# Projections spread over attention steps with a second input buffer, and middle-stage tables, first inputs and expert weights loaded at other times

## The chip, the cores and the metric

The kernel runs on one core of a Trainium2 chip. The metric is the time of one execution on the device in microseconds (us), median of several runs. The engines are TensorE (PE in the rows, its weight loads PEld), VectorE (DVE), ScalarE (ACT), GpSimd (POOL) and SyncE (SP), which here only issues transfers. A "DMA" is a transfer carried out by 16 DMA engines; SyncE's transfers form one queue, GpSimd's another.

## What is computed

Two transformer layers with the layer norm behind each sum, on x of shape (8, 512, 256):

```python
x = _layernorm(x + _L0_attn_ref(x, ...))   # softmax attention, 16 heads of 16, ALiBi bias
x = _layernorm(x + _L0_ffn_ref(x, ...))    # base + shared low rank + 6 routed low-rank experts, top 2
x = _layernorm(x + _L1_attn_ref(x, ...))   # linear attention, elu(q)+1, elu(k)+1, 16 heads
x = _layernorm(x + _L1_ffn_ref(x, ...))    # shared expert 256-512-256 and 8 routed ones, top 2, gelu
```

## The kernel before

The program has three phases, one after the other, each closed by a barrier of all engines: attention, middle, experts.

**Attention** goes over the 8 batches (batch 0 unrolled, 1 to 6 a loop, 7 unrolled). A batch is worked in four quads of heads, q = 0 to 3, and each quad in eight units, u = 0 to 7; "(q, u)" is such a place. In a unit TensorE writes the scores of one key tile and half of the queries (L435; on four units of quad 0 with bias products, L442 and L447), ScalarE takes the exponential (L556), and after every second unit TensorE multiplies the probabilities with v (L419, "pv"). The softmax's row maxima are made two quads ahead: two 128x512 products per unit (L457) go to a ring of three PSUM banks, `ps_ring`, which VectorE empties with a max-reduce (L600). The same ring carries the projections: the table `JOBS` says behind which unit TensorE computes the query-key projections of the next batch (four "qk" jobs of six 128x512 products, from x split in two parts, `xhi` and `xlo`), the value projections ("v", 16 matmuls, L401; half 1 is of the current batch, half 0 of the next), and the transposes of the maxima ("mt", L405). `X_SPLIT` says where ScalarE makes `xhi` (L512); GpSimd makes `xlo` (L322). `SPLITS` says after which `bend` (L354, which multiplies the diagonal blocks of the probabilities) GpSimd splits a finished projection into `qkhi` and `qklo` (L332, L334). VectorE's `add_bv` (L581) writes v and first waits until the pv products that read the old v are done.

SyncE copies the split projections inside SBUF to stacked operands: 4 transfers per half batch for the maxima (`max_stack_loads`, `qm` and `km`), 12 for the scores (`stack_loads`, `qs` and `ks`), 128 KB each, and 8 KB of negated maxima per quad (`mrow_load`, `qs<-mneg`), without which the quad's first scores don't start. It works through them in the order of `row` (L275 to L303). The x of the next batch is loaded there too (`x_load`, L243), after both v halves that read the old one.

**Middle** is a software pipeline over the batches with four stages: step i does stage A (output projection of batch i), B (feed-forward of batch i-1), C (linear attention of i-2) and D (routing of i-3). SyncE's `load(b)` brings five transfers: attention output twice, the inverse denominators twice, and x. GpSimd multiplies the first two (`yT`, L952) and adds the bias to x (`xb_A`, L942), TensorE multiplies (`out`, L982), VectorE sums and normalises. The block begins with load(0), 15 transfers of weights and biases, and the loads are followed in step 1 by GpSimd's `loads_behind` (L947): 9.5 MB of expert weights.

**Experts** routes the tokens by indirect transfers and runs the shared and the routed experts tile by tile.

Of the kernel before, what the change touches and what calls it, by code (L numbers as in the profile page):

```python
# [60 lines left out]
def attention_phase(nc, ctx, block_ctx, a, ident, o_dram, rec_dram, slots_dram, zero_done):  # L61
# [153 lines left out]
    def _(sp):  # L215
# [26 lines left out]
        def x_load(b):  # L242
            sp.dma_start(xT[:, :, :], a["xT"][b]).then_inc(x_in, 16)  # L243
# [31 lines left out]
        def row(b, first, last):  # L275
            if not last:
                sp.wait_ge(full["v"], 2 * b + 2)
                x_load(b + 1)
# [474 lines left out]
def middle_phase(nc, ctx, block_ctx, a, ident, o_dram, rec_dram, x3_dram, gates_all, picks, loads_behind):  # L753
# [6 lines left out]
    w_out = sb("w_out", [P, KC, D])  # L760
    w_lora = sb("w_lora", [P, KC, NA + E0])
    w_base = sb("w_base", [P, KC, D])
    w_up = sb("w_up", [NA, D])
    w_hi = sb("w_qkv1_hi", [P, KC, 3 * D], F32R)
    w_lo = sb("w_qkv1_lo", [P, KC, 3 * D], F32R)
    w_proj = sb("w_proj", [P, KC, D])
    w_route = sb("w_route", [P, KC, E1])
    b_out = sb("b_out", [P, 1, D])
    b_base = sb("b_base", [P, 1, D])
    b_proj = sb("b_proj", [P, 1, D])  # L770
    b_route0 = sb("b_route0", [P, 1, E0])
    b_route1 = sb("b_route1", [P, 1, E1])
    blocks = sb("blocks", [P, 1, NB])
# [1193 lines left out]
```

## Time and profile before

| | us |
|---|---|
| median of 3 runs | 1375.4 |
| the runs | 1369.95 to 1376.0 |
| the profiled execution, its own time | 1369.17 |
| its span, first to last instruction | 1367.4 |
| attention: start, until the first scores | 0 to 62.5 |
| attention: batches 0 to 7 | 62.5 to 507.5 |
| from the last pv to step 2 of the middle | 507.5 to 585.2 |
| middle, step 2 to the end | 585.2 to 865 |
| experts | 865 to 1367.4 |

Over the whole span TensorE is busy 86%, VectorE 56%, ScalarE 42%, GpSimd 31%; the mean DMA rate is 103 GB/s. The profile's chain of work that ended last reaches back only into the expert phase (TensorE 24% of the span, GpSimd 6%), since the barriers hide what came before. Attention and the seam behind it have to be read from waits, windows and timelines.

### The profile page before, as it was taken

How to read it: one execution, taken by the hardware profiler on the slowest of the kernel's cores; microseconds unless marked ns; L12 is line 12 of the kernel's file. 1: busy time of each engine (PE TensorE's matmuls, PEld its weight loads, DVE VectorE, ACT ScalarE, POOL GpSimd, SP SyncE). 2: the span in 40 equal slices, each digit the busy share in tenths (PEclk: the TensorE clock that was granted, in tenths of full speed). 3: DMA queues.
4: the chain of work that ended last, by engine and by line, in shares of the span. 5: the costliest groups of instructions: out<-in, count | busy, mean ns of one | idle time of the engine just before them, and what ended most of it. 6: DMA issues, size and time to landing. Idle time of an engine off the chain costs nothing. (4 is left out here: it accounts for less than half of the span.)

```text
span 1367.4 us, 23510 instructions
## 1 busy us (share of the span) xinstructions
PE 1174.9 (86%) x6708; PEld 799.1 (58%) x6709; DVE 765.9 (56%) x1839; ACT 568.8 (42%) x882; POOL 428.7 (31%) x368
## 2 busy tenths in 40 slices
PE   3699999999999972489999998686899999999885
PEld 2355555555555531378878876454566666666553
DVE  4577767777777822368888775542222222222487
ACT  3066766666666670022222232222233333333353
POOL 4043535435344342332222110277300000000575
PEclk8599999999999995799999998798899999999998
DMA  7856776867868638612222000374111221111454
GB/s 135 94 79 127 104 136 110 139 125 106 140 113 136 112 89 254 231 48 63 62 62 61 15 16 16 122 268 145 57 61 61 65 67 63 65 61 61 124 174 138
DMA packets 89115, 140.37 MB, mean 103 GB/s; under 512 B 14128, under 2 KB 54944, under 8 KB 88496
## 3 DMA queue, kind: packets, MB, share of 16 engines
q1 hardware_dynamic: 79728, 103.06, 36.7%
q0 software_dynamic: 9344, 36.78, 8.3%
q8 instruction: 22, 0.36, 0.1%
q14 instruction: 21, 0.17, 0.1%
HBM read 61.67 MB, written 44.30 MB: 77 GB/s over the span
## 5 line engine op out<-in xcount | busy, mean ns | idle before, releaser
L600 DVE TENSOR_REDUCE mx<-ps_ring 128x1 f32<-128x512 f32 x512 | 322.8, 682 | 95.4 <-PE ps_ring L457 91.0
L556 ACT ACTIVATE probs<-ps_sc 128x1024 f32<-128x1024 f32 x256 | 253.3, 1024 | 154.1 <-PE ps_sc L447 77.2
L457 PE MATMUL ps_ring<-km,qm 48*128 48x512 f32 x512 | 207.2, 481 | 24.3 <-DMA km<-qkhi 14.2
L1643 PE MATMUL ps_up<-expert_w,xT 128*128 (+1 forms) x416 | 202.1, 609 | 11.9 <-ACT xT L1699 11.9
L1659 PE MATMUL ps_y<-expert_w,hT 128*128 (+1 forms) x832 | 202.5, 387 | 3.9 <-ACT hT L1711 3.9
L435 PE MATMUL ps_sc<-qs,ks 64*128 64x256 f32 x1024 | 167.0, 304 | 12.8 <-DMA qs<-mneg 11.7
L457 PEld LDWEIGHTS ps_ring<-km,qm 48*128 48x128 f32 x512 | 98.3, 194 | 135.3 <-DVE mx L600 87.1
L354 POOL TENSOR_TENSOR probs<-probs,near_exp 128x512 f32<-128x512 f32 x96 | 122.7, 1282 | 158.9 <-ACT probs L556 158.9
L1659 PEld LDWEIGHTS ps_y<-expert_w,hT 128*128 128x128 f32 x832 | 153.7, 195 | 22.1 <-ACT hT L1711 4.4
L1624 POOL DMA_INDIRECT got<-routed_scratch,slot x64 | 62.6, 979 | 325.6 <-DMA routed_scratch<-yrow 306.0
L1795 DVE TENSOR_TENSOR pre<-ps_up,b 128x512 f32<-128x512 f32 x104 | 71.8, 691 | 150.0 <-PE ps_up L1643 147.5
L419 PE MATMUL ps_o<-probs,v 128*32 128x512 f32 x1024 | 137.3, 608 | 1.6 <-POOL probs L354 1.5
L1711 ACT COPY hT<-ps_h 128x512 f32<-128x512 f32 x104 | 60.9, 585 | 177.1 <-PE ps_h L1651 177.1
L435 PEld LDWEIGHTS ps_sc<-qs,ks 64*128 64x128 f32 x1024 | 117.1, 189 | 23.3 <-DMA qs<-mneg 12.2
L1643 PEld LDWEIGHTS ps_up<-expert_w,xT 128*128 128x128 f32 x416 | 72.6, 195 | 65.6 <-issue 51.4
L1699 ACT COPY xT<-ps_x 128x256 f32<-128x256 f32 x104 | 38.6, 371 | 113.2 <-PE ps_x L1635 112.4
L1802 DVE TENSOR_TENSOR yrow<-ps_y,b 128x256 f32<-128x256 f32 x72 | 30.5, 424 | 87.9 <-PE ps_y L1659 87.9
L1635 PEld LDWEIGHTS ps_x<-ident,xrow 128*128 128x128 f32 x208 | 30.0, 146 | 81.6 <-issue 55.3
L1611 POOL DMA_INDIRECT slots_scratch<-x_all,slot x64 | 61.7, 964 | 30.4 <-issue 18.9
L1705 ACT ACTIVATE hid<-pre 128x512 f32<-128x512 f32 x104 | 65.8, 633 | 6.0 <-DVE pre L1795 5.9
L1651 PE MATMUL ps_h<-ident,hid 128*128 128x128 f32 x416 | 63.3, 275 | 2.3 <-ACT hid L1705 2.3
L982 PE MATMUL ps_mid<-w_out,yT 128*128 128x256 f32 x128 | 33.4, 421 | 34.1 <-POOL yT L952 34.1
(218 smaller groups left out, 1644.6 us busy)
## 6 DMA issues: line engine op xcount, KB each, us to landing
slots_scratch<-zeros POOLq DMA_DIRECT2D x8, 1152.0 KB, 5.8
xrow<-slots_scratch SPq DMA_DIRECT2D x72, 128.0 KB, 2.0
routed_scratch<-yrow SPq DMA_DIRECT2D x72, 128.0 KB, 1.7
qs<-qkhi SPq DMA_DIRECT2D x64, 128.0 KB, 6.1
ks<-qkhi SPq DMA_DIRECT2D x64, 128.0 KB, 7.5
o_scratch<-oT SPq DMA_DIRECT2D x32, 256.0 KB, 3.5
expert_w<-in_rw_dram POOLq DMA_DIRECT2D x2, 4096.0 KB, 25.4
xT<-in_xT_dram SPq DMA_DIRECT2D x8, 512.0 KB, 3.8
```

The source lines that it names most:

```text
L354: pool.tensor_tensor(block, block, near_exp[:, q - 1, kt // 2, :, :], ALU.mult).then_inc(bent, 1)
L419: m = pe.matmul(ps_o[VW * j:VW * j + VW, :].rearrange("p (f c) -> p f c", f=2), v[:, kt, QUAD * q + j, :], probs[:, kt, :, HALF * j:HALF * ...
L435: m = pe.matmul(bank[e][:, jj, :], ks[side(e):side(e) + 64, 2 * q + jj, P * kt:P * kt + P], qs[side(e):side(e) + 64, 2 * q + jj, HALF * f: ...
L457: pe.matmul(ps_ring[:, bank, :], qm[side(e):side(e) + SUB + HD, 2 * q + jj, P * qt:P * qt + P], km[side(e):side(e) + SUB + HD, 2 * q + jj, ...
L556: act.activation(probs[:, kt, f, :], ps_sc[:, 2 * f:2 * f + 2, :].rearrange("p a b -> p (a b)"), ACT.Exp).then_inc(exp_done, 1)
L600: dve.tensor_reduce(mx[:, q % 2, c:c + 1], ps_ring[:, bank, :], AX.X, ALU.max, negate=True).then_inc(mx_done, 1)
L1624: pool.indirect_dma_start(got[:, t, k, :], None, y_dram, bass.IndirectOffsetOnAxis(ap=slot[:, k, i:i + 1], axis=0)).then_inc(gathered[t], 16)
L1643: m = pe.matmul(ps_up[:, par, :], xT[:, k, :], w1[:, e, k, :], start=k == 0, stop=k == KC - 1)
L1651: m = pe.transpose(ps_h[:, par, P * c:P * c + P], hid[:, P * c:P * c + P], ident[:, :])
L1659: m = pe.matmul(ps_y[:, par, 0:D], hT[:, c, :], w2[:, e, c, :], start=c == 0, stop=c == FC - 1)
L1705: act.activation(hid[:, :], pre[:, :], ACT.Gelu).then_inc(gelu_done, 1)
L1795: dve.tensor_tensor(pre[:, :].rearrange("p (o f) -> p o f", o=1), ps_up[:, par:par + 1, :], b1[:, e, :], ALU.add).then_inc(up_free, 1)
```

## The change

Four things are moved.

1. Attention's jobs. The v half 1 goes from (0, 1) to (1, 5), half 0 from (2, 3) to (3, 3); the second qk job goes from (1, 0) to (1, 1), the fourth from (2, 7) to (2, 5). `xhi` of the next batch is made at (0, 2), not (0, 5). GpSimd splits the first projection at the start of the batch (it waits there for the job at (0, 7)), the second after bend (1, 1), the third after (2, 0), the fourth after (2, 2).
2. A second buffer, `xS`, holds the x that is split for the qk jobs. It is loaded at the top of each batch as soon as `xlo` of the one before is made. The v jobs keep `xT`, which gets its own load of the same 512 KB (`xv_load`) in the middle of the batch, after v half 1 and ahead of the stack loads of quads 0 and 1.
3. The middle's weights, biases and constants are packed on the host into one table of 128 x 4608 numbers (2.36 MB), loaded into `arena` before the last batch of attention, together with batch 0's five inputs, into `io` (1.57 MB). The attention block waits for them at its end. Middle and experts use `arena` and `io` in place of buffers of their own; attention's small start tables now lie in `probs`, and TensorE waits for `mrows_done` before its first scores.
4. Expert weights. The shared expert's go from step 1 to step 3, the routed ones' to steps 4 to 7, two experts (twice 1 MB) a step.

```diff
 JOBS = {
-    (0, 1): [("v", 1)], (0, 2): [("mt", 0)], (0, 7): [("qk", 0)],
-    (1, 0): [("qk", 1)], (1, 2): [("mt", 0)],
-    (2, 1): [("qk", 2)], (2, 2): [("mt", 0)], (2, 3): [("v", 0)], (2, 7): [("qk", 3)],
-    (3, 2): [("mt", 0)],
+    (0, 2): [("mt", 0)], (0, 7): [("qk", 0)],
+    (1, 1): [("qk", 1)], (1, 2): [("mt", 0)], (1, 5): [("v", 1)],
+    (2, 1): [("qk", 2)], (2, 2): [("mt", 0)], (2, 5): [("qk", 3)],
+    (3, 2): [("mt", 0)], (3, 3): [("v", 0)],
 }
-X_SPLIT = (0, 5)
+X_SPLIT = (0, 2)
 RECIP = (2, 6)
-SPLITS = {(1, 0): (0, 1), (2, 1): (2,), (3, 0): (3,)}
+SPLITS = {(1, 1): (1,), (2, 0): (2,), (2, 2): (3,)}
...
         def x_load(b):
-            sp.dma_start(xT[:, :, :], a["xT"][b]).then_inc(x_in, 16)
+            sp.dma_start(xS[:, :, :], a["xT"][b]).then_inc(x_in, 16)
+
+        def xv_load(b):
+            sp.dma_start(xT[:, :, :], a["xT"][b]).then_inc(xv_in, 16)
...
         def row(b, first, last):
             if not last:
-                sp.wait_ge(full["v"], 2 * b + 2)
+                sp.wait_ge(xlo_done, KC * (b + 1))
                 x_load(b + 1)
...
             if not last:
+                sp.wait_ge(full["v"], 2 * b + 2)
+                xv_load(b + 1)
                 stack_loads(b + 1, 0, False)
...
             row(b, False, False)
+        sp.dma_start(arena[:, :], a["mid_table"]).then_inc(next_in, 16)
...
+        for c in range(KC):
+            sp.dma_start(io[:, 0, L * c:L * c + L], heads[c][:, 0:HD, :]).then_inc(next_in, 16)
+            sp.dma_start(io[:, 1, L * c:L * c + L], inverse[c].to_broadcast((H // KC, HD, L))).then_inc(next_in, 16)
+        sp.dma_start(io[:, 2, :].rearrange("p (t d) -> p t d", t=KT), a["x"][0].rearrange("(i p) d -> p i d", p=P)).then_inc(next_in, 16)
         row(B - 1, False, True)
         o_store(NQ * B - 1)
         sp.wait_ge(o_out, 16 * NQ * B)
+        sp.wait_ge(next_in, 16 * (2 + 2 * KC))
...
             if not last:
                 x_low(b + 1)
+            if not last:
+                split(b + 1, 0, False)
             for q in range(1, NQ):
                 for kt in range(KT):
                     bend(b, q, kt)
...
-        load(0)
-        for k, (t, name) in enumerate(WEIGHTS):
...
-            sp.dma_start(w_stage[k], a["w_qkv1"][:, k, :]).then_inc(weights_in, 16)
...
         def body(i):
-            if isinstance(i, int) and i == 1:
-                for dst, src, s in loads_behind:
+            if isinstance(i, int) and i == 3:
+                for dst, src, s in loads_behind[:4]:
                     pool.dma_start(dst, src).then_inc(s, 16)
+            if not isinstance(i, int):
+                for dst, src, s in loads_behind[4:]:
+                    pool.dma_start(dst[:, bass.ds(2 * i - 8, 2)], src[:, bass.ds(2 * i - 8, 2)]).then_inc(s, 16)
```

How the order changes on the engines. TensorE in the attention loop, quad 0, units 1 and 2 (`ps_ring<-km,qm` is a product for the maxima, `ps_sc<-qs,ks` scores, `ps_ring<-wv,xT` the value projection; x8 is 8 products, each issued as two matmuls in the trace), before:

```order
L457 MATMUL ps_ring<-km,qm 128x512
L435 MATMUL ps_sc<-qs,ks 128x256 x4
L202 ISA
L457 MATMUL ps_ring<-km,qm 128x512
L202 REGISTER_ALU
L401 MATMUL ps_ring<-wv,xT 128x128 x8
L202 ISA
L457 MATMUL ps_ring<-km,qm 128x512
```

The same place in the changed kernel, whose line numbers are 18 to 20 higher:

```order
L477 MATMUL ps_ring<-km,qm 128x512
L455 MATMUL ps_sc<-qs,ks 128x256 x4
L205 ISA
L477 MATMUL ps_ring<-km,qm 128x512
L205 REGISTER_ALU
L477 MATMUL ps_ring<-km,qm 128x512
L450 REGISTER_ALU
L455 MATMUL ps_sc<-qs,ks 128x256 x4
```

The value projection is gone from between the two units. It stands now behind unit 5 of quad 1, the other half behind unit 3 of quad 3.

SyncE in the loop, around the end of quad 1 (store of the output, load of the denominators, then the stack loads for quads 0 and 1 of the next batch), before:

```order
L247 ISA
L247 DMA o_scratch<-oT 128x512
L250 REGISTER_ALU
L252 ISA
L252 DMA den<-o_scratch 128x1x64
L231 REGISTER_ALU
L218 DMA qs<-qkhi 16x4x512
```

and in the changed kernel:

```order
L253 DMA o_scratch<-oT 128x512
L256 REGISTER_ALU
L258 ISA
L258 DMA den<-o_scratch 128x1x64
L298 ISA
L249 DMA xT<-in_xT_dram 128x1024
L234 REGISTER_ALU
L221 DMA qs<-qkhi 16x4x512
```

A 512 KB load, with a wait for v half 1 (L298), stands ahead of the 12 stack loads and the `qs<-mneg` load of quad 3 that follows them.

SyncE behind the loop, ahead of the last batch, before:

```order
L306 REGISTER_ALU
L306 COMPARE_AND_BRANCH
L247 DMA o_scratch<-oT 128x512
L240 DMA qs<-mneg 2x8x128
L218 DMA qs<-qkhi 16x4x512
```

and in the changed kernel:

```order
L315 COMPARE_AND_BRANCH
L317 DMA arena<-in_mid_table_dram 128x4608
L321 DMA io<-o_scratch 128x1x512
L322 DMA io<-rec_scratch 128x1x512
L321 DMA io<-o_scratch 128x1x512
L322 DMA io<-rec_scratch 128x1x512
L323 DMA io<-in_x_dram 128x4x256
L253 DMA o_scratch<-oT 128x512
L243 DMA qs<-mneg 2x8x128
L221 DMA qs<-qkhi 16x4x512
```

Six transfers with 3.9 MB stand ahead of everything that the last batch takes from SyncE.

## Rows read from the trace of the kernel before

**Rows 1.** Windows by stage: length, busy time (instructions) per engine, clock, DMA share, GB/s.
```profile
119.10:177.05 57.95, 55.34 (x413) 31.75 (x412) 43.01 (x71) 37.79 (x43) 26.13 (x24) 0.97 0.74 123
235.01:291.85 56.84, 53.88 (x413) 30.66 (x412) 42.98 (x71) 37.78 (x42) 26.08 (x24) 1.00 0.76 124
507.50:585.20 77.70, 23.85 (x84) 18.77 (x84) 23.00 (x73) 5.36 (x12) 23.09 (x18) 0.68 0.69 235
585.20:865.00 279.80, 255.06 (x1452) 221.07 (x1452) 202.77 (x736) 77.66 (x173) 57.11 (x24) 0.96 0.15 43
```

**Rows 2.** Waits of TensorE in batch 3: total us, times, longest us.
```profile
PE ps_ring L405 <- DVE v L581: 0.9, 1, 0.9
PE ps_ring L457 <- DVE mx L600: 0.9, 2, 0.6
PE ps_ring L457 <- DMA km<-qkhi: 0.4, 1, 0.4
PE ps_ring L397 <- POOL xlo L322: 0.4, 1, 0.4
```

**Rows 3.** Timeline of batch 3, quad 0: start, duration, instruction, [idle before <- releaser].
```profile
236.75 2.05 PE L401 MATMUL ps_ring<-wv,xT 128*128 128x128 f32 x16
...
241.00 0.69 DVE L581 TENSOR_TENSOR v<-ps_ring,bv 128x512 f32<-128x512 f32 x1 [3.10 <-PE ps_o L419]
```

**Rows 4.** Timeline, SyncE's issues: first of the 12 stack loads, then the maxima's.
```profile
263.62 0.60 SPq L218 DMA_DIRECT2D qs<-qkhi  x1
...
271.33 0.57 SPq L240 DMA_DIRECT2D qs<-mneg  x1
```

**Rows 5.** Windows while these stack loads run and after (columns of rows 1).
```profile
265.60:278.60 13.00, 12.93 (x97) 8.13 (x94) 10.07 (x18) 8.39 (x10) 5.96 (x6) 1.00 1.06 130
278.60:283.00 4.40, 4.32 (x34) 2.18 (x35) 3.13 (x6) 3.21 (x5) 3.12 (x3) 1.00 0.00 0
```

**Rows 6.** Timeline of TensorE, the first scores of quad 3.
```profile
279.18 0.61 PE L435 MATMUL ps_sc<-qs,ks 64*128 64x256 f32 x3
```

**Rows 7.** Windows during the start's loads of 4 KB rows (columns of rows 1).
```profile
2.00:4.00 2.00, 0.00 (x0) 0.00 (x0) 0.00 (x0) 0.15 (x1) 0.93 (x1) 1.00 0.91 326
```

**Rows 8.** Windows of batch 1, then of batch 3 at the same place.
```profile
125.20:128.70 3.50, 2.55 (x18) 1.68 (x21) 3.50 (x7) 2.04 (x3) 0.00 (x0) 1.00 0.52 203
128.70:132.10 3.40, 3.40 (x27) 2.38 (x20) 1.80 (x4) 0.82 (x2) 0.00 (x0) 0.50 0.75 134
...
241.20:244.60 3.40, 2.53 (x18) 1.67 (x21) 3.40 (x7) 1.93 (x3) 0.00 (x0) 1.00 0.46 182
```

**Rows 9.** Timeline of ScalarE: batch 7's first exponential, then those of (0, 7) and (1, 0).
```profile
462.11 1.02 ACT L556 ACTIVATE probs<-ps_sc 128x1024 f32<-128x1024 f32 x1 [0.67 <-PE ps_sc L447]
...
476.16 1.94 ACT L556 ACTIVATE probs<-ps_sc 128x1024 f32<-128x1024 f32 x2 [0.76 <-PE ps_sc L447]
```

**Rows 10.** Timeline of GpSimd in the middle's steps 0 and 1.
```profile
525.55 2.33 POOL L952 TENSOR_TENSOR yT<-oraw,scale 128x1024 f32<-128x1024 f32 x1 [11.49 <-DMA b_out<-in_b_out_dram]
...
551.01 2.33 POOL L952 TENSOR_TENSOR yT<-oraw,scale 128x1024 f32<-128x1024 f32 x1 [16.69 <-DMA scale<-rec_scratch]
564.70 2.34 POOL L942 TENSOR_TENSOR xb_A<-x_in_sb,b_out 128x1024 f32<-128x1024 f32 x1 [11.35 <-DMA x_in_sb<-in_x_dram]
```

**Rows 11.** Timeline: load(1) is issued; load(2) is issued, and its yT.
```profile
530.21 0.62 SPq L890 DMA_DIRECT2D oraw<-o_scratch  x1
...
567.06 0.62 SPq L890 DMA_DIRECT2D oraw<-o_scratch  x1
...
577.29 2.35 POOL L952 TENSOR_TENSOR yT<-oraw,scale 128x1024 f32<-128x1024 f32 x1 [7.91 <-DMA scale<-rec_scratch]
```

**Rows 12.** Timeline of the seam: TensorE's steps 1 and 2, VectorE's first sum.
```profile
553.40 6.34 PE L982 MATMUL ps_mid<-w_out,yT 128*128 128x256 f32 x16 [13.56 <-POOL yT L952]
...
567.07 1.29 DVE L1194 TENSOR_TENSOR res_A<-ps_mid,xb_A 128x512 f32<-128x512 f32 x2 [26.01 <-POOL xb_A L942]
...
585.21 1.11 PE L971 MATMUL ps_mid<-ident,x_B 128*128 128x128 f32 x4 [7.43 <-DVE x_B L1217]
```

More of the change, by code:

```diff
@@ L110, in attention_phase @@
     x_in = sem("x_in")
+    xv_in = sem("xv_in")
     cleared = sem("cleared")
@@ L321, in x_low @@
                 pool.wait_ge(xhi_done, KC * b + k + 1)
-                pool.tensor_tensor(xlo[:, k, :], xT[:, k, :], xhi[:, k, :].bitcast(F32), ALU.subtract).then_inc(xlo_done, 1)
+                pool.tensor_tensor(xlo[:, k, :], xS[:, k, :], xhi[:, k, :].bitcast(F32), ALU.subtract).then_inc(xlo_done, 1)
         def split(b, w, first):
@@ L511, in x_high @@
             for k in range(KC):
-                act.copy(xhi[:, k, :], xT[:, k, :]).then_inc(xhi_done, 1)
+                act.copy(xhi[:, k, :], xS[:, k, :]).then_inc(xhi_done, 1)
         def qk_copy(arg, n, bank):
@@ L758, in sem, with chunked, row @@
         return ctx.enter_context(nc.semaphore(name))
[L760 to L763, printed above, removed]
+    at = {}
+    for name, size in MID_TABLE:
+        at[name] = arena[:, sum(n for _, n in MID_TABLE[:len(at)]):sum(n for _, n in MID_TABLE[:len(at) + 1])]
+    def chunked(name):
+        return at[name].rearrange("p (k f) -> p k f", k=KC)
+    def row(name):
+        return at[name].rearrange("p (o f) -> p o f", o=1)
+    w_out, w_lora, w_base, w_proj, w_route = (chunked(n) for n in ("w_out", "w_lora", "w_base", "w_proj", "w_route"))
+    w_up = at["w_up"][0:NA, :]
+    w_stage = chunked("w_qkv1")
+    b_out, b_base, b_proj, b_route0, b_route1, blocks, lane = (
+        row(n) for n in ("b_out", "b_base", "b_proj", "b_route0", "b_route1", "blocks", "lane"))
     w_hi = sb("w_qkv1_hi", [P, KC, 3 * D], F32R)
     w_lo = sb("w_qkv1_lo", [P, KC, 3 * D], F32R)
[L766 to L773, printed above, removed]
     eps = sb("eps", [P, 1])
-    lane = sb("lane", [P, 1, E1])
-    oraw = sb("oraw", [P, KC, L])
-    scale = sb("scale", [P, KC, L])
+    oraw = io[:, 0, :].rearrange("p (k t) -> p k t", k=KC)
+    scale = io[:, 1, :].rearrange("p (k t) -> p k t", k=KC)
+    x_in_sb = io[:, 2, :].rearrange("p (t d) -> p t d", t=KT)
     den = sb("den_last", [P, H * L // P])
     rec = sb("rec_last", [P, H * L // P])
-    x_in_sb = sb("x_in_sb", [P, KT, D])
     yT = sb("yT", [P, KC, L])
@@ L892, in load @@
             sp.dma_start(x_in_sb[:, :, :], a["x"][b].rearrange("(i p) d -> p i d", p=P)).then_inc(x_in, 16)
-        load(0)
-        for k, (t, name) in enumerate(WEIGHTS):
-            src = a[name]
-            if src.shape[0] == 1:
-                src = src.to_broadcast(tuple(t.shape))
-            sp.dma_start(t[tuple(slice(None) for _ in t.shape)], src).then_inc(first_in if k < FIRST else weights_in, 16)
-        for k in range(KC):
-            sp.dma_start(w_stage[k], a["w_qkv1"][:, k, :]).then_inc(weights_in, 16)
         dens = o_dram.rearrange("(b q) (j r) c -> b (q j) r c", q=NQ, r=VW)[B - 1]
@@ L1384, in layout_middle @@
     }
+    table = np.zeros((P, (E1 + 1) * F1), np.float32)
+    at = 0
+    for name, size in MID_TABLE:
+        part = parts[name].reshape(parts[name].shape[0], size)
+        table[:len(part) if len(part) > 1 else P, at:at + size] = part
+        at += size
+    return {"mid_table": table}
 FC = F1 // P
```

71 lines of the change are left out of this document (37 added, 34 removed).

## The prediction

> **What bounds the kernel now.** I read the windows by stage first, then the waits inside one attention batch, then the timeline of the seam between attention and middle.
>
> A batch of attention takes 56.84 us, of which TensorE works 53.88, while VectorE works 42.98 and ScalarE 37.78 [rows 1]. TensorE is the bound, and what a batch can win is its 2.96 us of idle time. The waits of batch 3 name 2.6 of them: 0.9 for VectorE's `add_bv`, 0.9 in two waits for maxima (0.6 and 0.3), 0.4 for the stacked `km`, 0.4 for `xlo` [rows 2].
>
> The seam is another matter: in 77.70 us TensorE works 23.85 [rows 1]. Its timeline shows three waits, all of GpSimd for transfers: 11.49 us until table and biases are there, 16.69 for the inputs of batch 1 (attention output and denominators), 11.35 for its x [rows 10]. TensorE and VectorE hang behind them: the products of batch 1 start at 553.40 after 13.56 idle, the sum at 567.07 after 26.01 idle, step 2 at 585.21 [rows 12]. From there the middle is bound by TensorE (255.06 of 279.80 us) at a DMA share of 0.15 [rows 1].
>
> **The seam, part by part.** Table and inputs of batch 0 are in SBUF when the block begins, so `yT` of batch 0 starts at 525.55 - 11.49 = 514.06: 11.49 us earlier. load(1) is issued when `yT` and `xb_A` of batch 0 are done; it moves from 530.21 to 518.72 [rows 11]. Now its `yT` starts 551.01 - 530.21 = 20.8 us after the issue, because the expert weights move at the same time. load(2), which has no such company, needs 577.29 - 567.06 = 10.23 us [rows 11]. So `yT` of batch 1 starts at 528.95 and ends 2.33 later, at 531.3. x follows within the time of `yT`, as in step 2. TensorE's 16 products take 6.34 us (at the half clock, as in rows 12) and end at 537.7; the second half of the sum ends 0.8 later, at 538.5. Now the sum runs from 567.07 to 568.36, so it is 29.9 us earlier. Other than now, TensorE has its products for the feed-forward still ahead then, which I charge with 1.1 us. Step 2 starts 28.8 us earlier. **-29 us.** If load(1) were as slow as now, only the first wait and part of the second would go: -12 (lower bound of the gain). If the clock came back early and VectorE's normalisation of x_B ran without its gap: -33.
>
> Of the Trainium skill, DMA: Bandwidth & Descriptors, section Queues, rings and completion order, says that each DMA engine takes turns between the queues, packet by packet. By that rule GpSimd's weights slow SyncE's load as long as both have work, and the rows agree (20.8 us against 10.23 us).
>
> The expert weights, 2 MB in each of steps 4 to 7, add two issues on GpSimd per step. They run beside 280 us in which the DMA share is 0.15 and GpSimd works 57.11 of 279.80 us [rows 1]: nothing. If that cover were gone they would cost their issues, about 1 us a step.
>
> **An attention batch, part by part.**
> - v half 1 leaves (0, 1). `add_bv` stood there for 3.10 us for the pv products of (0, 2), with the ring blocked behind it [rows 3]; at (1, 5) those are long done. TensorE gets back 0.9 and the 0.3 of maxima behind it: -1.2 [rows 2].
> - `xhi` and `xlo` three units earlier: -0.4, the wait for `xlo` [rows 2].
> - The second qk job one unit later and its split one bend later, against quad 0 that is some 3 us shorter: issue of the `km` loads and the need for them move alike. 0.4 stays (0 to 0.8).
> - VectorE gets a pause in quad 3, where it is level with TensorE: of the 0.6 wait at the end of the batch I take 0.3 off.
> - v half 0 leaves quad 2 for quad 3. Its work, 2.05 us [rows 3], is the same there, but this uncovers something. The 12 stack loads for the next batch start at 263.62, and the `qs<-mneg` load that quad 3 needs is behind them in the same queue [rows 4]. They keep the DMA engines at a share of 1.06 until 278.60, then it is 0.00 [rows 5]: 15.0 us. The scores of quad 3 start at 279.18, that is 15.56 after 263.62, just not waiting [rows 6]. In the changed kernel TensorE is there after 15.56 - 2.05 = 13.5 us. The transfers still need 15.0, and a 512 KB load now stands ahead of them: 1.6 us at 326 GB/s [rows 7], most of which falls in the time before the first stack load moves. The new wait is 1.5 to 3.1 us; I take 1.7. Queued behind it on TensorE are all of quad 3 and v half 0; ScalarE and VectorE run dry with it.
>
> Sum: -1.2 - 0.4 - 0.3 + 1.7 = -0.2 us a batch. The batches hardly change; six of them give -1. Batch 0 has no wait for pv products and the new wait too: +1.
>
> For the stack loads, the same section of the Trainium skill says that each DMA engine consumes a queue's descriptors in their order. Rows 5 and 6 neither need nor refute it, as quad 3 doesn't wait now.
>
> **The last batch.** 3.9 MB stand ahead of its first transfers. They go out once the output store of (3, 3) is issued, some 5 to 8 us before the batch (462.11 [rows 9]). At 326 GB/s the table takes 7.2 us, the inputs 8 to 10 as in load(2), and GpSimd's clearing of slots shares the engines for 3 to 4: done 10 to 16 us into the batch. Quad 1 needs its maxima when its first exponential does, now 15.0 us into the batch (477.1 - 462.1 [rows 9]), then 15.0 - 2.05 - 1.2 = 11.7. Wait 0 to 4.5; I take 1. Its gain is the 1.2: 0.
>
> **The sum.** Attention 0 (-1 + 1 + 0), seam -29, the rest 0. On the profiled execution, 1369.2, that is 1340; on the median, 1375.4, it is 1346. The runs lie between 1369.95 and 1376.0, and I give the middle, **1344 us**.
>
> **Rivals.**
> A, the batches lose. The new wait of quad 3 is at its upper bound, and the clock falls behind it. In batch 1 TensorE worked 2.55 of 3.50 us around the `add_bv` wait, and the granted clock was 0.50 (1.2 GHz) in the next 3.40; batch 3 shows 2.53 of 3.40 at the same place and no fall [rows 8]. Batch 1 is 57.95 - 56.84 = 1.1 us longer [rows 1]. A wait of 2 us or more makes a fall likelier. With +1.3 for the wait and +1.1 for the clock, seven batches give +17: 1361. For it: the queue has 0.6 us of slack now and loses 2.05. Against: the clock falls of batches 1 and 2 go with the `add_bv` wait.
> The Trainium skill (TensorE: Matmul & The Clock Gate, Part 1) says that the gate passes a share of the pulses set by how busy TensorE has been lately; by it alone each batch with the new wait may be slowed, as here.
> B, the queue doesn't bind. If the stack loads are issued earlier than I think, or quad 3's maxima overtake them, the batch gives its 1.9 us: seven times, -13, 1331.
> C, load(1) stays slow, because the transfers of the inputs are slow by themselves so soon after the barrier: seam -12, 1361.
> D, the table and inputs block the last batch: 3.9 MB at the rate of rows 1's batches (124 GB/s) are 32 us, and quad 1 waits some 12: 1356.
> E, **slower**. The stack loads' queue takes over the batches: the 512 KB fall wholly ahead of them, and each DMA transfer behind waits in turn, also those for quads 0 and 2, with the half clock after each. It beats the seam's gain from 29 / 7 = 4.1 us a batch; at 6 it is +42: 1386. Rows 5 speak against it: 4.4 us of empty queue follow the stack loads, which absorb such a delay before quad 0.
>
> **Chances.** Forecast 0.56, A 0.17, B 0.11, C 0.06, D 0.06, E 0.04. Measurement tells some 0.5% from no change (7 us). Faster by more has all but E and a fringe of A: 0.94; within 0.5%: 0.02; slower: 0.04. The range from 1330 to 1362 takes in B, A, C and D, and the difference between profiled run and median.
>
> **What would show it.** The `yT` of step 0 right behind the barrier; of batch 1 about 10 us after its load's issue; step 2 some 49 us after the last pv, not 78. No wait of `add_bv` for pv products, none for `xlo`, but in each of batches 0 to 6 one wait of TensorE's first scores of quad 3 for `qs<-mneg`, 1.5 to 3 us. Batches of 56 to 57.5 us. Wrong would be: batches below 55.5 (B) or above 58.5 (A), step 2 over 60 us behind the last pv (C), a wait of over 5 us at quad 1 of the last batch (D).

## The result and the profile after

| | before | after |
|---|---|---|
| median, us | 1372.7 (4 runs) | 1351.5 (4 runs) |
| the runs | 1369.0 to 1376.0 | 1349.5 to 1361.6 |
| profiled execution, its span | 1367.4 | 1347.9 |

The ratio is 0.986, with a 95% interval from 0.983 to 0.989: 19.5 us faster in the profiled spans. The forecast of 1344 was 7.5 us too low, the range holds the time. That says little of the reasons, as the stages show.

Windows of the changed kernel by stage (columns of rows 1): batch 0, batches 1 to 6, batch 7 to its last pv, seam, steps 3 to 6 of the middle:

```profile
64.32:125.93 61.61, 57.39 (x397) 33.67 (x395) 43.10 (x70) 37.41 (x41) 24.85 (x22) 0.86 0.43 74
125.93:455.69 329.76, 316.28 (x2473) 181.89 (x2472) 260.96 (x426) 227.28 (x253) 157.43 (x139) 1.00 0.79 144
455.69:504.51 48.82, 42.13 (x342) 19.83 (x341) 21.88 (x37) 33.16 (x36) 17.85 (x15) 0.97 0.49 112
504.51:551.37 46.86, 22.84 (x86) 18.07 (x85) 24.10 (x73) 5.36 (x12) 21.22 (x12) 0.72 0.38 116
584.60:738.69 154.09, 137.38 (x770) 117.80 (x768) 123.19 (x413) 40.39 (x92) 42.16 (x24) 0.96 0.36 109
```

The same stages of the kernel before:

```profile
64.13:119.09 54.96, 53.11 (x397) 31.19 (x395) 42.59 (x70) 36.96 (x41) 24.67 (x22) 0.97 0.46 73
119.09:462.11 343.02, 326.24 (x2473) 186.16 (x2472) 257.88 (x426) 226.75 (x252) 156.28 (x139) 0.99 0.75 123
462.11:507.48 45.37, 41.17 (x342) 19.83 (x341) 21.54 (x37) 32.94 (x36) 17.90 (x15) 1.00 0.44 87
507.48:585.21 77.73, 23.85 (x84) 18.77 (x85) 23.00 (x73) 5.36 (x12) 23.09 (x18) 0.68 0.69 235
618.25:756.71 138.46, 130.55 (x769) 113.47 (x768) 112.86 (x413) 40.22 (x92) 37.96 (x16) 1.00 0.22 61
```

After minus before, row by row: +6.65, -13.26, +3.45, -30.87, **+15.63**; the start, step 2 and all behind step 6 make -1.1. Sum -19.5. The seam does what was forecast. The middle, forecast at nothing, takes half of that back, and attention comes out at -3 instead of 0.

In the seam, GpSimd in the changed kernel (answers to rows 10):

```profile
511.08 2.33 POOL L962 TENSOR_TENSOR yT<-io 128x1024 f32<-128x1024 f32 x1
...
525.24 3.77 POOL L962 TENSOR_TENSOR yT<-io 128x1024 f32<-128x1024 f32 x1 [9.52 <-DMA io<-rec_scratch]
528.97 2.34 POOL L949 TENSOR_TENSOR xb_A<-io,arena 128x1024 f32<-128x1024 f32 x1
```

The first wait (11.49) is gone, the second fell from 16.69 to 9.52, the third from 11.35 to none. The second `yT` takes 3.77 us and not 2.33: until 526.8 VectorE works on `w_qkv_lo`, two instructions with two inputs in SBUF. The engines get in each other's way, and in the seam VectorE meets it too, in the four instructions that normalise x_A, beside the next `yT` and `xb_A` (540.92 to 545.61):

```profile
540.91 5.50 DVE L1228 TENSOR_SCALAR x_A<-res_A,mean_var_A,rstd_A 128x256 f32<-128x256 f32 x4
```

Undisturbed they take 1.38.

Where the 15.6 us went is seen in step 4 of the middle. VectorE in the changed kernel, in the routing chain of stages B and D, then TensorE behind it:

```profile
642.39 0.19 DVE L1269 TENSOR_TENSOR shift_D<-logit_D,top_D 128x32 f32<-128x32 f32 x1
...
644.42 2.30 DVE L1282 TENSOR_TENSOR pick_all<-arena,idf_D 128x32 f32 x1
646.64 2.38 DVE L1282 TENSOR_TENSOR pick_B<-arena,idf_B 128x32 f32<-128x32 f32 x1
648.95 0.18 DVE L1282 TENSOR_TENSOR pick_all<-arena,idf_D 128x32 f32 x1
...
651.46 0.97 PE L1087 MATMUL ps_mid<-ident,hid 128*112 128x128 f32 x4 [3.07 <-DVE hid L1310]
```

GpSimd in the same kernel at the same time:

```profile
644.32 2.35 POOL L962 TENSOR_TENSOR yT<-io 128x1024 f32<-128x1024 f32 x1 [17.17 <-DMA io<-rec_scratch]
646.63 2.34 POOL L949 TENSOR_TENSOR xb_A<-io,arena 128x1024 f32<-128x1024 f32 x1
```

Two of VectorE's instructions, 32 elements wide and 0.18 us long elsewhere, take 2.30 and 2.38; each ends 0.05 us behind a GpSimd operation. So `hid` (the hidden values of the feed-forward, scaled by the routing's weights) comes 4.3 us late and TensorE waits 3.07. Before, the same GpSimd pair stands 16.0 us into step 4 and not 21.6:

```profile
668.04 2.35 POOL L952 TENSOR_TENSOR yT<-oraw,scale 128x1024 f32<-128x1024 f32 x1 [12.56 <-DMA scale<-rec_scratch]
670.35 2.35 POOL L942 TENSOR_TENSOR xb_A<-x_in_sb,b_out 128x1024 f32<-128x1024 f32 x1
...
671.33 1.42 DVE L1258 TENSOR_TENSOR shift_B<-logit_B,top_B 128x32 f32<-128x32 f32 x1
```

There it catches only the tail of one small instruction (1.42). It comes later in the changed kernel because GpSimd's 2 MB of weights are issued at 626.04, 2.8 us ahead of SyncE's load of the next batch; its `yT` then starts 15.5 us behind the load's issue (628.85), 9.9 in the kernel before (658.19). TensorE's waits over steps 3 to 6, after:

```profile
PE ps_mid L1087 <- DVE hid L1310: 8.5, 4, 3.1
...
PE ps_mid L1079 <- DVE kv_bd L1321: 1.5, 1, 1.5
```

Before it is 1.1 us for `hid`. Steps of 33.8 to 35.3 us became 37.5 to 40.1. The waits explain 8.9; TensorE's busy time, 137.38 us for 130.55, explains 6.8, with the half clock that now follows the waits (granted clock 0.96 over these steps, 1.00 before).

**Theory 1**: GpSimd's operations collide with VectorE's, and the weights only shift them there. **Theory 2**: the bytes or the late inputs cost the time themselves. **Theory 3**: the slower steps come from the tables lying in `arena` and `io`.

### The profile page after: what moved, and what is told of

Same layout as the page of the kernel before. It is cut to its first block and busy times, and to the rows that moved or that the text cites. A ratio compares the mean times of both kernels' runs of the same rounds, so it can differ in the third digit from the quotient of the medians.

```text
span 1347.9 us, 23552 instructions
## 1 busy us (share of the span) xinstructions
PE 1173.8 (87%) x6708; PEld 799.3 (59%) x6709; DVE 781.7 (58%) x1839; ACT 570.2 (42%) x882; POOL 434.7 (32%) x374
## 5 line engine op out<-in xcount | busy, mean ns | idle before, releaser
L455 PE MATMUL ps_sc<-qs,ks 64*128 64x256 f32 x1024 | 170.4, 308 | 20.5 <-DMA qs<-mneg 19.4
L1642 POOL DMA_INDIRECT io<-routed_scratch,slot x64 | 62.5, 976 | 325.2 <-DMA routed_scratch<-yrow 305.6
L1813 DVE TENSOR_TENSOR pre<-ps_up,arena 128x512 f32<-128x512 f32 x104 | 71.9, 691 | 148.6 <-PE ps_up L1661 146.0
L1653 PE MATMUL ps_x<-ident,xrow 128*128 128x128 f32 x208 | 41.1, 280 | 25.5 <-DMA xrow<-slots_scratch 20.1
```

The lines of the kernel that those rows point to most:

```text
L455: m = pe.matmul(bank[e][:, jj, :], ks[side(e):side(e) + 64, 2 * q + jj, P * kt:P * kt + P], qs[side(e):side(e) + 64, 2 * q + jj, HALF * f: ...
L1642: pool.indirect_dma_start(got[:, t, k, :], None, y_dram, bass.IndirectOffsetOnAxis(ap=slot[:, k, i:i + 1], axis=0)).then_inc(gathered[t], 16)
L1653: m = pe.transpose(ps_x[:, P * k:P * k + P], xrow[:, par, P * k:P * k + P], ident[:, :])
```

## The experiments

**1. The weights behind xb_A.** In GpSimd's body of a step the issues move:

```diff
         def body(i):
-            if isinstance(i, int) and i == 3:
...
-                    pool.dma_start(dst[:, bass.ds(2 * i - 8, 2)], src[:, bass.ds(2 * i - 8, 2)]).then_inc(s, 16)
             if active("A", i):
...
                 biased("A", i, x_in_sb, b_out)
+            if isinstance(i, int) and i == 3:
...
+                    pool.dma_start(dst[:, bass.ds(2 * i - 8, 2)], src[:, bass.ds(2 * i - 8, 2)]).then_inc(s, 16)
```

> The changed kernel, with one thing moved: in each step of the middle GpSimd issues the expert weights behind yT and xb_A of that step instead of at its start; same transfers, same bytes. Theory 1 (collision): the changed kernel's steps 3 to 6 last 154.1 us instead of 138.5, because the 2 MB of weights delay the next batch's inputs by some 5 us, GpSimd's yT and xb_A then run beside VectorE's routing chain, and two of its 0.2 us instructions take 2.3 us each, so that hid comes late for TensorE. With the weights behind xb_A the inputs come in time: steps 3 to 6 at 138 to 140 us, no wait of TensorE for hid over 1 us, total 1351.5 - 14.5 = 1337. Theory 2 (the load is too much wherever it stands in a step): still 150 to 154, total 1348 to 1351. Theory 3 (the steps are slower because the tables now lie in arena and io): no change, 1351.

Measured: 1336.8 us, ratio to before 0.972 (0.967 to 0.977). Steps 3 to 6:

```profile
589.33:726.86 137.53, 130.26 (x769) 113.56 (x768) 111.35 (x413) 40.17 (x92) 42.15 (x24) 1.00 0.37 123
```

Same bytes (DMA share 0.37 for 0.36), VectorE busy 111 us instead of 123, granted clock 1.00. The bytes as such are out, and so is theory 3; 14.7 us are back.

**2. yT behind hid**, the weights as in the changed kernel:

```diff
                     pool.wait_ge(full["out"], 2 * i)
+                if not isinstance(i, int) or i >= 2:
+                    pool.wait_ge(hid_done, i - 1)
```

> The changed kernel with the weights where it has them, and one wait added: from the step after next on, GpSimd starts yT only when VectorE's hid of the current step is done, so that yT and xb_A can't run beside the routing chain. The transfers are as late as in the changed kernel. Theory 1 (collision): no VectorE instruction of the routing chain over 0.6 us, TensorE's wait for hid gone, steps 3 to 6 at 139 to 143 us (yT and xb_A may now meet other VectorE work behind hid), total 1338 to 1342. Theory 2 (the late inputs or the bytes themselves cost the time): 154 us or more, since yT starts even later, total 1351 to 1356.

Measured: 1364.9, 13 us slower than the changed kernel, where theory 1 had expected a gain. VectorE and TensorE in step 4:

```profile
658.43 0.56 DVE L1312 TENSOR_TENSOR hid<-hid,w_B 128x384 f32<-128x384 f32 x1
658.90 5.45 DVE L1230 TENSOR_SCALAR x_A<-res_A,mean_var_A,rstd_A 128x256 f32<-128x256 f32 x4
...
666.32 1.56 PE L984 MATMUL ps_mid<-ident,arena 128*128 128x128 f32 x8 [2.84 <-DVE arena L1364]
```

The routing chain is clean, as expected, and the number expected was wrong: the collision moved to the four instructions that normalise x_A (5.45 us instead of 1.38). VectorE makes `y`, which lies in `arena`, behind them, and TensorE waits for that. By itself this does not part the theories, since yT is also later. So:

**3. Both edits together.** The diffs of 1 and 2 are both in. GpSimd's pair waits for `hid` alone and no longer for a transfer, and it stands beside x_A.

> The changed kernel with the two edits to the middle together: the weights behind xb_A (alone: steps 3 to 6 in 137.5 us, total 1336.8) and GpSimd's yT held back until hid is done (alone: 156.9 us, total 1364.9). The transfers are in time here, only GpSimd's two operations stand where VectorE normalises x_A. Theory 1 (what costs is the place of GpSimd's yT and xb_A against VectorE's work, whatever put them there): the four x_A instructions take 5.4 us together instead of 1.4 in each step, steps 3 to 6 at 152 to 158 us, total 1357 to 1366. Theory 2 (late transfers or their bytes cost the time, the collision is a bystander): steps 3 to 6 at 138 to 141 us, total 1337 to 1340.

Measured: 1364.4. Over steps 3 to 6, VectorE's x_A (busy us, mean ns):

```profile
L1230 DVE TENSOR_SCALAR x_A<-res_A,mean_var_A,rstd_A 128x256 f32<-128x256 f32 x16 | 21.8, 1422 | 0.0
```

and the first of TensorE's waits, for `y`:

```profile
PE ps_mid L984 <- DVE arena L1364: 10.2, 4, 2.8
```

The same group with the weights behind xb_A alone:

```profile
L1228 DVE TENSOR_SCALAR x_A<-res_A,mean_var_A,rstd_A 128x256 f32<-128x256 f32 x16 | 5.5, 408 | 0.0
```

Steps 3 to 6 take 156.8 us with the weights behind xb_A, 156.9 with the weights ahead (experiment 2), 137.5 with GpSimd's pair at its old place. The place decides: it costs 19 us without any late transfer. TensorE never waits for `yT` in these steps, so its being late costs nothing by itself.

**4. Part 4 undone**: all weights in step 1 again, the rest as changed.

```diff
-            if isinstance(i, int) and i == 3:
+            if isinstance(i, int) and i == 1:
                 for dst, src, s in loads_behind[:4]:
                     pool.dma_start(dst, src).then_inc(s, 16)
-            if not isinstance(i, int):
                 for dst, src, s in loads_behind[4:]:
-                    pool.dma_start(dst[:, bass.ds(2 * i - 8, 2)], src[:, bass.ds(2 * i - 8, 2)]).then_inc(s, 16)
+                    for k in range(4):
+                        pool.dma_start(dst[:, 2 * k:2 * k + 2], src[:, 2 * k:2 * k + 2]).then_inc(s, 16)
```

> The changed kernel with part 4 of the change undone: all 9.5 MB of expert weights are issued by GpSimd in step 1 ahead of yT, as in the kernel before (the routed ones in pieces of two experts). The rest of the change stands. What the prediction says of the seam: load(1) is slow again, its yT 20 us behind the issue instead of 9.5 and its x later still (34.5 us behind the issue before, 13.2 in the changed kernel), so the sum of batch 1 starts some 20 us later and step 2 some 65 to 69 us behind the last pv instead of 46.9. Theory 1 on top: steps 3 to 6 go back to 138 to 140 us, so the total is 1351.5 + 20 - 15 = 1357. If the weights have nothing to do with the middle's loss: 1371.

Measured: 1354.6 (1348.3 to 1363.7). Seam, then steps 3 to 6:

```profile
508.79:571.07 62.28, 24.40 (x84) 19.09 (x84) 22.53 (x73) 5.36 (x12) 26.14 (x24) 0.66 0.68 231
604.89:741.78 136.89, 130.10 (x769) 113.57 (x768) 109.98 (x413) 40.12 (x92) 37.95 (x16) 1.00 0.21 62
```

+15.4 in the seam, where 18 to 22 had been expected, and -17.2 in the middle. So part 3 (table and first inputs) gives the seam 77.7 - 62.3 = 15.4, and part 4 on top of it the other 15.4.

**5. Part 4 alone**, on the kernel before.

```diff
-            if isinstance(i, int) and i == 1:
-                for dst, src, s in loads_behind:
+            if isinstance(i, int) and i == 3:
+                for dst, src, s in loads_behind[:4]:
                     pool.dma_start(dst, src).then_inc(s, 16)
+            if not isinstance(i, int):
+                for dst, src, s in loads_behind[4:]:
+                    pool.dma_start(dst[:, bass.ds(2 * i - 8, 2)], src[:, bass.ds(2 * i - 8, 2)]).then_inc(s, 16)
...
-        pe.wait_ge(w_in, 64)
+        pe.wait_ge(w_in, 160)
```

The last line, which the changed kernel has too, makes TensorE wait in the expert phase for the weights that now come in pieces.

> The kernel before with part 4 of the change alone: the shared expert's weights in step 3, the routed ones' in steps 4 to 7, instead of all in step 1. If parts 3 and 4 each do what the runs so far say: the seam gets shorter by some 16 to 20 us (load(1) at 10 us instead of 20.8, and its x in time), steps 3 to 6 get longer by some 15 us (138.5 to 153 or 154) by the collision of GpSimd's yT and xb_A with VectorE's routing, total 1367 to 1373: part 4 alone is worth nothing. If the loss in the middle needs the table in arena: 1352 to 1356.

Measured: 1369.4, ratio 0.998 (0.996 to 1.000).

```profile
510.87:570.59 59.72, 23.06 (x84) 18.18 (x84) 24.02 (x73) 5.36 (x12) 20.87 (x12) 0.67 0.54 154
603.89:757.33 153.44, 138.08 (x769) 118.69 (x768) 122.16 (x413) 40.38 (x92) 42.27 (x24) 0.94 0.36 110
```

-18 in the seam, +15 in steps 3 to 6 without `arena` in sight: theory 3 is out a second time, and part 4 by itself brings next to nothing. Its gain in the seam is 18.0 alone and 15.4 on top of part 3, so the two parts overlap a little.

**6. The old job tables** in the changed kernel: `JOBS` is also as before, and the split at the start of a batch is out.

```diff
-X_SPLIT = (0, 2)
+X_SPLIT = (0, 5)
-SPLITS = {(1, 1): (1,), (2, 0): (2,), (2, 2): (3,)}
+SPLITS = {(1, 0): (0, 1), (2, 1): (2,), (3, 0): (3,)}
```

> The changed kernel with the tables of attention's jobs, of xhi and of the splits as in the kernel before (v half 1 at (0, 1), half 0 at (2, 3), qk jobs at (1, 0) and (2, 7), xhi at (0, 5), splits at (1, 0), (2, 1), (3, 0)); the second buffer of x, the early table and inputs and the spread weights stay. It tells what the tables alone are worth. By the prediction's steps: the waits for add_bv (0.9 and 0.3) and for xlo (0.4) come back, no wait for the maxima of quad 3; batches 3 to 6 at 56.8, with half-clock stretches behind the add_bv wait in some batches 57.9; batch 0 at 55 to 57 instead of 61.6. Sum over batches 0 to 6: +13 for batches 1 to 6, -5 for batch 0, total 1351.5 + 8 = 1359.5. Rival (the tables bring nothing in sum, as the prediction had it with -0.2 us a batch): 1350 to 1353.

Measured: 1374.4, 15 us more than expected. Batches 0, 1 to 6, 7:

```profile
64.81:120.83 56.02, 54.17 (x397) 32.01 (x395) 42.59 (x70) 37.04 (x41) 24.82 (x22) 0.95 0.48 81
120.83:466.97 346.14, 328.84 (x2473) 186.75 (x2472) 257.96 (x426) 227.02 (x253) 156.22 (x139) 0.98 0.76 131
466.97:524.48 57.51, 44.41 (x342) 21.31 (x341) 21.59 (x37) 32.99 (x36) 17.88 (x15) 0.88 0.54 133
```

Batches 0 to 6 are near what was expected: the tables are worth 14 to 16 us over batches 1 to 6 (331.87 in experiment 10, 329.76 above) and cost 5.6 in batch 0. The surprise is batch 7. Here SyncE issues the 3.9 MB at 465.52, 1.5 us before the batch, and quad 1 waits 9.0 us for its maxima. With the new tables it is 448.11, 7.6 us before the batch, and 3.4. So the early table needs the new job tables, which the prediction did not see. That the late issue makes the whole wait is inferred from these times; no run moves the table alone under the old job tables.

**7. Table and inputs later inside the last batch.**

```diff
             mrow_load(2, NQ * b + 2)
+            if last:
+                sp.dma_start(arena[:, :], a["mid_table"]).then_inc(next_in, 16)
...
             mrow_load(3, NQ * b + 3)
+            if last:
+                for c in range(KC):
+                    sp.dma_start(io[:, 0, L * c:L * c + L], heads[c][:, 0:HD, :]).then_inc(next_in, 16)
...
-        sp.dma_start(arena[:, :], a["mid_table"]).then_inc(next_in, 16)
...
         row(B - 1, False, True)
```

> The changed kernel with the 3.9 MB for the middle issued later inside the last batch: the table behind the maxima of quad 2, the inputs of batch 0 behind the maxima of quad 3, instead of both ahead of the batch. If the backlog in the queue is what makes the last batch wait 3.4 us for its maxima at quad 1 (with a stretch at half clock right behind): that wait goes, the last batch takes 44.3 to 45.5 us from first exponential to last pv instead of 48.8, total 1351.5 - 4 = 1347.5. Rival: the transfers only move the wait, to the scores of quad 3 or to the end of the block, where the output store and the barrier wait for them: 1350 to 1354.

Measured: 1357.1, not faster. The wait at quad 1 is gone and another has come (below, of TensorE's waits in batch 7), so the batch takes 50.0 us. The seam is 51.0 us:

```profile
PE ps_o L441 <- ACT oT L549: 5.0, 2, 4.7
```

The output store of quad 1 is issued at 489.62 behind the 1.6 MB of inputs; ScalarE, which needs the buffer `oT` again, waits 4.48 us for it, and pv behind ScalarE. The rival was right that the wait only moves, though its 1350 to 1354 was too low. The place of the inputs was the fault, that of the table was not (experiment 9). The seam's extra 4 us are the collision again, as the next experiment shows.

**8. The load of xT behind the stack loads.**

```diff
-                sp.wait_ge(full["v"], 2 * b + 2)
-                xv_load(b + 1)
                 stack_loads(b + 1, 0, False)
             mrow_load(3, NQ * b + 3)
+            if not last:
+                sp.wait_ge(full["v"], 2 * b + 2)
+                xv_load(b + 1)
```

> The changed kernel with the 512 KB load of x for the v jobs (and its wait for v half 1) moved behind the 12 stack loads and the maxima of quad 3, instead of ahead of them. In the changed kernel TensorE waits for these maxima in three of seven batches: 2.4 us in batch 0, 1.1 in batch 3, 1.4 in batch 5, and the clock falls to a half behind the first. Theory of the prediction (this load costs 1.6 us of the path to quad 3): the waits of batches 3 and 5 go, that of batch 0 falls under 1 us and its half-clock stretch goes, batch 0 from 61.6 to about 57, total 1351.5 - 6 = 1345.5. Rival: the time of the stack loads varies by itself (13.3 to 15.3 us from first issue to last landing in the changed kernel) and the x load hides beside them: waits as before, 1350 to 1353. It would be slower, 1356 or more, if v half 0 at (3, 3) then waits for its x.

Measured: 1351.3, no gain in sum. In batches 1 to 6 the wait stays (3.3 us in six batches; 2.3 in three for the changed kernel on another chip), so there the rival was right. (The expectation gives the changed kernel's waits in batches 3 and 5 as 1.1 and 1.4; the view of waits has 0.7 and 1.1.)

```profile
PE ps_sc L456 <- DMA qs<-mneg: 3.3, 6, 0.6
```

In batch 0 it falls from 2.4 to 1.0, the half clock behind it goes, and the batch takes 56.6 us instead of 61.6. But this run's seam is 51.7 us: TensorE waits there 5.5 us for VectorE's `hid` of step 1, 1.6 in the changed kernel's. Two small VectorE instructions ahead of `hid` stand beside GpSimd's `yT` (539.71 to 542.05) and `xb_A` (542.01 to 544.35):

```profile
539.85 2.22 DVE L1299 SCALAR_TENSOR_TENSOR gsum_B<-gsum_B 128x4 f32<-128x4 f32 x1
...
542.32 2.07 DVE L1307 TENSOR_TENSOR w_B<-kept_B,gsum_B 128x32 f32<-128x32 f32 x1
```

In the changed kernel they take 0.17 and 0.19 us. Experiment 7 has the same pair at 2.23 and 2.07. So a shift of a microsecond or two in the seam decides what GpSimd's pair hits, and it ate the gain of batch 0.

**9. The candidate**: weights behind xb_A as in 1, the table (not the inputs) behind the maxima of quad 2 as in 7, and the maxima of quad 3 between the eighth and the ninth stack load:

```diff
-                for row, src, w in ((0, qkhi, 0), (1, qklo, 0), (2, qkhi, 0), (0, qkhi, 1), (1, qkhi, 1), (2, qklo, 1)):
+                for n, (row, src, w) in enumerate(((0, qkhi, 0), (1, qklo, 0), (2, qkhi, 0), (0, qkhi, 1), (1, qkhi, 1), (2, qklo, 1))):
+                    if between and 6 * e + n == 8:
+                        between()
...
-                stack_loads(b + 1, 0, False)
-            mrow_load(3, NQ * b + 3)
+                stack_loads(b + 1, 0, False, lambda: mrow_load(3, NQ * b + 3))
+            else:
+                mrow_load(3, NQ * b + 3)
```

> A candidate with three moves on the changed kernel: the weights behind xb_A in each step; of the 3.9 MB ahead of the last batch only the inputs (1.6 MB) stay there, the table (2.4 MB) is issued behind the maxima of quad 2; and the load of quad 3's maxima is issued between the eighth and the ninth of the 12 stack loads. By parts: the middle -14.7 as measured; the last batch without the wait of 3.4 us at quad 1 and its half clock, some 45.5 us from first exponential to last pv instead of 48.8: -3.3; the wait at quad 3 gone in every batch, batch 0 at 57 instead of 61.6 and some 2 us over batches 1 to 6: -6. Total 1351.5 - 24 = 1327.5. If the inputs alone still block quad 1 of the last batch, or the store of the output waits behind the table: 1331 to 1335.

Measured: 1324.9, ratio 0.965 (0.962 to 0.969).

**10 and 11. The changed kernel and the candidate side by side.**

> The changed kernel as it is, beside the others on the same chip, so that the stages compare: 1350 to 1355, batches 1 to 6 at 54.7 to 55.7 us, seam 46 to 52, steps 3 to 6 at 150 to 155.

> The candidate with the three moves once more, as the measure for the next one: 1322 to 1328, 27 us under the changed kernel on the same chip: 15 to 17 in steps 3 to 6, 4 to 6 in the last batch, 5 to 6 in batch 0, 1 to 4 in batches 1 to 6.

Measured: 1353.7 and 1327.1, ratios to before 0.988 (0.982 to 0.994) and 0.968 (0.963 to 0.972). The changed kernel:

```profile
64.41:126.00 61.59, 57.39 (x397) 33.67 (x395) 43.08 (x70) 37.42 (x41) 24.81 (x22) 0.86 0.43 74
126.00:457.87 331.87, 316.32 (x2473) 181.63 (x2472) 261.05 (x426) 227.61 (x252) 157.46 (x139) 1.00 0.80 143
457.87:507.42 49.55, 44.18 (x342) 20.90 (x341) 21.89 (x37) 33.16 (x36) 17.83 (x15) 0.90 0.45 110
507.42:554.60 47.18, 23.33 (x85) 18.38 (x85) 24.01 (x73) 5.36 (x12) 21.17 (x12) 0.69 0.39 113
587.92:741.40 153.48, 138.43 (x769) 119.24 (x768) 121.52 (x413) 40.49 (x92) 42.17 (x24) 0.94 0.36 110
```

The candidate:

```profile
64.33:120.59 56.26, 54.24 (x397) 32.24 (x395) 42.98 (x70) 37.32 (x42) 24.87 (x22) 0.92 0.46 81
120.59:448.85 328.26, 316.36 (x2473) 181.97 (x2472) 260.64 (x426) 227.15 (x252) 157.53 (x139) 1.00 0.80 140
448.85:492.96 44.11, 40.67 (x342) 19.52 (x341) 21.80 (x37) 33.07 (x36) 17.88 (x15) 1.00 0.60 154
492.96:539.14 46.18, 23.02 (x84) 18.16 (x84) 20.14 (x73) 5.37 (x12) 21.25 (x12) 0.73 0.38 108
572.75:709.59 136.84, 130.07 (x770) 113.62 (x769) 109.77 (x413) 40.16 (x92) 42.12 (x24) 1.00 0.36 123
```

-5.3 in batch 0, -3.6 in batches 1 to 6, -5.4 in batch 7, -1.0 in the seam, -16.6 in the middle. No wait for the maxima of quad 3 is left, nor for those of batch 7's quad 1.

**12. Two edits more**: the first four transfers of a load are issued right behind yT, without waiting for xb_A, and the second qk job and its split go back to (1, 0).

```diff
+            sp.wait_ge(xb_done["A"], b)
             sp.dma_start(x_in_sb[:, :, :], a["x"][b].rearrange("(i p) d -> p i d", p=P)).then_inc(x_in, 16)
...
-                sp.wait_ge(xb_done["A"], i + 1)
                 load(i + 1)
...
-    (1, 1): [("qk", 1)], (1, 2): [("mt", 0)], (1, 5): [("v", 1)],
+    (1, 0): [("qk", 1)], (1, 2): [("mt", 0)], (1, 5): [("v", 1)],
...
-SPLITS = {(1, 1): (1,), (2, 0): (2,), (2, 2): (3,)}
+SPLITS = {(1, 0): (1,), (2, 0): (2,), (2, 2): (3,)}
```

> The candidate with two more edits. In the middle SyncE issues the first four transfers of a load as soon as yT has read the old inputs, and waits for xb_A only ahead of x: in the seam load(1) starts 2.3 us (one xb_A) earlier, -2 there. In attention the second qk job and its split go back to (1, 0), one unit earlier, so that the maxima's stacks land earlier: of the wait for km at quad 2 (0.7 to 1.1 us) some 0.7 a batch goes, -4 over the batches. Total 6 under the candidate on the same chip: 1319. Rival: the qk job at (1, 0) waits itself, for xhi, xlo or the ring, and gives the time back (that is why batches of the kernel before have 0.11 of q copies there): 1322 to 1326.

Measured: 1322.9, ratio 0.964 (0.960 to 0.968): not to be told from the candidate (0.963 to 0.972). `km` at quad 2 is waited for as before (0.77 us a batch), and the seam is 48.5 us, not shorter. Its timeline, VectorE:

```profile
510.52 5.47 DVE L1232 TENSOR_SCALAR x_A<-res_A,mean_var_A,rstd_A 128x256 f32<-128x256 f32 x4 [0.75 <-ACT rstd_A L1133]
515.91 3.23 DVE L1331 CAST w_qkv_hi<-arena 128x768 fp32r<-128x768 f32 x2
```

and GpSimd:

```profile
510.83 2.34 POOL L960 TENSOR_TENSOR yT<-io 128x1024 f32<-128x1024 f32 x1 [7.29 <-DMA io<-rec_scratch]
513.13 2.39 POOL L953 TENSOR_TENSOR xb_A<-io,arena 128x1024 f32<-128x1024 f32 x1
```

The load did come earlier: yT stands 11.9 us behind its forerunner instead of 14.3. Just there VectorE normalises x_A, and the four instructions take 5.47 us instead of 1.38. The same mechanism took the gain.

## Why the prediction was right or wrong

- **The seam: right.** yT of step 0 was forecast 11.49 us earlier, at 514.06; attention ended 3.0 earlier than before, and it stands at 511.08. load(1) is issued at 515.74, 3.0 before the 518.72 forecast, and its yT follows 9.5 us later (10.2 forecast). The sum of batch 1 ends at 535.0, as forecast less the 3.0 (535.5). Behind it, what the -29 left out: x_B takes 1.38 us and not 4.33 (this the bound of -33 had), and x_A takes 5.50 and not 1.37, which nothing in the prediction has. Step 2 comes 46.9 us behind the last pv, not 49: -30.9 for -29. Experiments 4 and 5 show both halves of it. Rivals C and E are out.
- **"The expert weights ... nothing": wrong**, +15.6 us. This is the step that failed. The weights were measured against average shares (DMA share 0.15, GpSimd 57.11 of 279.80 us), and the price without cover was set at the two issues, 1 us a step; it is 4. The rows that would have told it stood in view: GpSimd's yT waits for its transfer (16.69 in rows 10, 7.91 in rows 11), so whatever delays that transfer moves a 4.7 us pair of GpSimd operations against VectorE. The price of it showed in the seam of before: VectorE's four x_B instructions took 4.33 us beside xb_A and xb_B (579.60 to 584.35), 1.38 in later steps:

```profile
580.83 4.33 DVE L1217 TENSOR_SCALAR x_B<-res_B,mean_var_B,rstd_B 128x256 f32<-128x256 f32 x4 [0.68 <-ACT rstd_B L1118]
```

- **A batch, -0.2: wrong** by size, and in part in its terms. Batches without a wait at quad 3 take 54.7 us, 2.1 less than 56.84. That is near the -1.2, -0.4 and -0.3, but only by luck. In batch 2 the waits for `add_bv` and `xlo` are gone; the one for `km` is 1.1 and not 0.4, and the 0.6 for maxima, of which 0.3 was to go, is still there. The named waits fall by 0.9 in sum (2.6 to 1.7). Another 1.1 is TensorE's busy time, 53.88 to 52.76 us for the same 413 matmuls at full clock, which the prediction did not have; its cause is open. The wait for the maxima of quad 3 is 0.7 us in batch 3 and none in batch 2, not 1.7 in each; and the sum left out the two half-clock stretches behind `add_bv`, whose 1.1 us each rival A itself named. Six batches give -13.3, not -1. Rival B comes nearest. In the batches without the wait the DMA engines are through with the stack loads about 13 to 14 us after the first issue, where it was 15 in each batch before; why is open.
- **Batch 0, +1: wrong**, +6.7. The wait at quad 3 is 2.4 us and a half-clock stretch of 6.8 us follows, which is rival A in one batch of seven; experiment 8 and the candidate take 5 us of it out. A wait of 1.0 for `km` and a start at half clock that lasts until 74.7 instead of 67.2 stand beside it; how the rest splits between them is not shown.
- **The last batch, 0: wrong** by size. The bounds of the wait at quad 1 were 0 to 4.5 and 1 was taken; it is 3.4, with 3.4 us at half clock behind it. +3.5. (The second profile of the same kernel, experiment 10, has 2.2.)

The errors cancel: -3.0 for attention where 0 stood, -1.9 more in the seam, +15.6 in the middle, and some -1 behind it make +9.5 on the profiled run (1340 forecast, 1349.5 measured). So it was luck that the total fell near the forecast, and no evidence for its terms.

## What to carry to other kernels

Before a transfer is moved beside "idle" engines, look for the instruction that waits for the next transfer in each round, and ask which instruction of another engine it will then run beside; a busy share of 20% does not answer that. Issue bulk loads right behind the consumer of the small ones. And keep a bulk load out of a queue that carries a store whose buffer is about to be reused.

## What the hardware showed

A GpSimd tensor operation of 2.3 us holds up some VectorE instructions until it ends, and not others. Held up were small ones with two inputs in SBUF (0.18 us became 2.30 and 2.38, and 2.22 and 2.07 in experiment 8), the four normalising ones (1.38 became 5.45) and the casts of the weights in experiment 12 (two in 3.23 us, 1.02 in the candidate). Not held up were sums with one input in PSUM, and statistics and top-8 searches with one input: in step 4 of the kernel before, beside yT and xb_A, two such sums took 0.17 and 0.19 us, four statistics 1.39 and four searches 0.35, as without company. It works the other way too: in the seam of the changed kernel a `yT` that starts beside VectorE's `w_qkv_lo` takes 3.77 us instead of 2.33. The Trainium skill, SBUF — State Buffer, section SBUF: two separate sides, says that VectorE and GpSimd share a port pair as an exclusive lock, held for a whole instruction, which concerns VectorE operations with two SBUF inputs or in a 2-port mode, and that the loser blocks fully. The traces agree: in step 4 of the changed kernel the two long instructions end 0.05 us behind yT and xb_A.

TensorE's clock followed its waits closely. In steps 3, 4 and 6 of the changed kernel it waits 2.4, 3.1 and 2.2 us for `hid`, and behind each wait the granted clock is 0.50 (1.2 GHz) for 3.4 to 6.8 us. In step 5 it waits 1.5 and 0.8 us, and the clock stays at 1.00 (2.4 GHz), as at quad 3 of batch 3 (0.7 us). A wait thus cost up to twice its own length: in step 4 it is 3.07 us, and the step is 6.1 longer than before.
